# A fused feed-forward, attention, feed-forward layer on 8 cores: norms one tile on in the projections, bf16 copies of two more weights, attention's products in turn

### What does this kernel compute?

```python
def ffn(x):                                      # x: [16, T, D]
    thought = layer_norm(x)[:, -1, :] @ agg_w + agg_b          # last token only
    for _ in range(4):
        t = gelu(layer_norm(thought) @ d1_w + d1_b)            # d1_w: [2048, 8192]
        thought = thought + (t @ d2_w + d2_b)
    broadcast = (thought @ bc_w + bc_b)[:, None, :]
    gate = sigmoid(x @ gate_w + gate_b)
    return layer_norm(x + gate * broadcast) * out_gamma + out_beta

def attn(x):
    q, k, v = rms_norm(x @ Wq), rms_norm(x @ Wk), x @ Wv       # rms over the whole row
    q, k = rope(q), rope(k)
    p = softmax((q / sqrt(128)) @ k.T)                         # 4 query heads share a k, v head
    return (p @ v) @ Wo

x = x + 0.5 * ffn(norm(x)); x = x + attn(norm(x)); x = x + 0.5 * ffn(norm(x))
```

### What does the change do?

- Projections, ScalarE: the output norm of tile n+2 is applied in tile n after the attention norm, where tile n applied that of n+3 behind the squares. GpSimd: the rms scale of tile n comes before the scale of the output norm of n+3. VectorE and ScalarE: the sine tables come ahead of the first tile. SyncE: loads of tile n+3 come before the store of v.
- Wk and Wv are loaded at the end of the first stage (their buffer now lies elsewhere, and `freq` is filled at the kernel's start).
- `outer` holds four matrices: bf16 copies of Wo and the gate weights too, 16 copies in place of 8. Attention reads Wo and the last stage the gate weights from there, on SyncE's queue; before, GpSimd's queue read the fp32 weights and cast them.
- Attention, TensorE: a step's two scores, two values and two output products alternate (score, value, output, score, value, output); before, they came in pairs. ScalarE: the logarithm of a unit's key sum stands in step 5 and the exponential that inverts it in step 6; before, both in step 5.

```diff
-    outer = dint("outer", [2, D, D], BF16)
+    outer = dint("outer", [4, D, D], BF16)
...
 # SyncE, projections
                 for n in range(NT + 1):
-                    if n:
-                        store_v(n - 1)
                     if n + 3 < NT:
                         load(n + 3)
                     if n + 2 < NT:
                         store_x1(n + 2)
+                    if n:
+                        store_v(n - 1)
                     if n:
                         store_qkv(n - 1)
 # SyncE, attention
                 load_norm(1, ("ing", "inb"))
+                e.dma_start(wbig[:, :, :], outer[2].rearrange("(a p) n -> p a n", p=128)).then_inc(d_wb, 16)
                 load_x(0)
 # SyncE, last stage
                 for q in range(16):
                     store_piece(q)
+                    if q % 4 == 3:
+                        c = q // 4
+                        e.wait_ge(p_op, 4 * (NT - 4) + q + 1)
+                        e.dma_start(wbig[:, :, c * 512:(c + 1) * 512],
+                                    outer[3, :, c * 512:(c + 1) * 512].rearrange("(a p) n -> p a n", p=128)).then_inc(
+                            d_w4[c], 16)
 # GpSimd, end of the first stage and projections
+                e.wait_ge(p_win, 8 + 64 * (KSTEPS - 1) + 32 + KEPT[11] + 1)
                 e.dma_start(wkv[:, :, 0:KVW], kkv[:, :, :]).then_inc(d_wkv, 16)
                 e.dma_start(wkv[:, :, KVW:2 * KVW], vkv[:, :, :]).then_inc(d_wkv, 16)
...
-                    e.dma_start(outer[m, rows, :], w["bcw" if m else "aggw"][rows, :]).then_inc(d_outer, 16)
+                    e.dma_start(outer[m, rows, :], w[("aggw", "bcw", "ok", "gw")[m]][rows, :]).then_inc(
+                        d_outer, 16)
...
                     if n + 2 < NT:
                         ln_att(n + 2)
-                    if n + 3 < NT:
-                        ln_out(n + 3)
                     e.wait_ge(a_ss, 2 * n + 2)
...
                     e.tensor_tensor(rqk[:, sl, :], rqt[:, :], pw[:, :], ALU.pow).then_inc(g_rms, 1)
-                    if 4 <= n < 28 and n % 3 == 1:
-                        copy_outer((n - 4) // 3)
-                e.wait_ge(d_outer, 128)
+                    if n + 3 < NT:
+                        ln_out(n + 3)
+                    for i in range(16):
+                        if n == 3 + i * 25 // 16:
+                            copy_outer(i)
+                e.wait_ge(d_outer, 256)
 # GpSimd, last stage and attention
-                    e.wait_ge(p_op, 4 * (NT - 4) + 4 * c + 4)
-                    e.dma_start(wbig[:, :, c * 512:(c + 1) * 512],
-                                gwv[:, :, c * 512:(c + 1) * 512]).then_inc(d_w4[c], 16)
...
-            e.dma_start(wbig[:, :, :], okv[:, :, :]).then_inc(d_wb, 16)
 # ScalarE, projections
                         if n + 1 < NT:
                             att_norm(n + 1)
+                        if n and n + 2 < NT:
+                            out_norm(n + 2)
                         take(n, 1)
...
-                    if n + 3 < NT:
-                        out_norm(n + 3)
 # ScalarE, attention
                     if J % 8 == 5 and J >= 8:
+                        log_sum(J // 8 - 1)
+                    if J % 8 == 6 and J >= 8:
                         invert(J // 8 - 1)
 # VectorE, projections
+                tables()
                 mix(0)
...
                 mix(2)
-                tables()
 # TensorE, attention
-                    scores(2 * J)
-                    scores(2 * J + 1)
-                    if J >= LAG:
-                        values(J - LAG)
-                    if j == 4 and u:
-                        key_sum(u - 1)
-                    if u >= NH:
-                        project_out(u - NH, j)
+                    for i in range(2):
+                        scores(2 * J + i)
+                        if J >= LAG:
+                            values(J - LAG, i)
+                        if j == 4 and u and i == 0:
+                            key_sum(u - 1)
+                        if u >= NH:
+                            project_out(u - NH, j, i)
```

More of the change, by code:

```diff
@@ L369, in build_nc @@
         pw = sb("pw", [128, 2])
+        freq = sb("freq", [128, 64])
         sA = sb("sA", [128, NT, 2])
@@ L407, in sb1 @@
                 return sc.enter_context(nc.sbuf_tensor(n, s, d))
+            with ExitStack() as sc2:
+                xt = sc2.enter_context(nc.sbuf_tensor("xt", [128, 2, D], F32))
+            xtb = sb1("xtb", [128, 2, 2, 2048], BF16)
+            xfm = sb1("xfm", [128, 2, KT, 128], BF16)
+            sg = sb1("sg", [128, 2, D], BF16)
             th0 = thought_space("0", sb1, NW[0])
@@ L412, in build_nc @@
             stgb = sb1("stgb", [128, 4, 2, 2048], BF16)
-            with ExitStack() as sc2:
-                xt = sc2.enter_context(nc.sbuf_tensor("xt", [128, 2, D], F32))
-            xtb = sb1("xtb", [128, 2, 2, 2048], BF16)
             xn = sb1("xn", [128, D], BF16)
-            xfm = sb1("xfm", [128, 2, KT, 128], BF16)
-            sg = sb1("sg", [128, 2, D], BF16)
             bsel1 = sb1("bsel1", [128, 4, 2, 128], BF16)
@@ L424, in sb2 @@
                 return sc.enter_context(nc.sbuf_tensor(n, s, d))
-            freq = sb2("freq", [128, 64])
+            wkv = sb2("wkv", [128, KT, 2 * KVW], BF16)
             cosT = sb2("cosT", [128, TT, 64])
             sinT = sb2("sinT", [128, TT, 64])
-            wkv = sb2("wkv", [128, KT, 2 * KVW], BF16)
             x2t = sb2("x2t", [128, 3, D])
@@ L957, in prog_pool @@
             e.wait_ge(g_const, 8)
+            for j in range(64):
+                e.memset(freq[:, j:j + 1], float(INV_FREQ[j])).then_inc(g_tab, 1)
             def zero_consts(f):
@@ L1031, in ffn1, with proj @@
                                 qkv_[:, :, c * 512:(c + 1) * 512]).then_inc(d_gw[c], 16)
-            def proj():
+                e.wait_ge(p_win, 8 + 64 * (KSTEPS - 1) + 32 + KEPT[11] + 1)
                 e.dma_start(wkv[:, :, 0:KVW], kkv[:, :, :]).then_inc(d_wkv, 16)
                 e.dma_start(wkv[:, :, KVW:2 * KVW], vkv[:, :, :]).then_inc(d_wkv, 16)
-                for j in range(64):
-                    e.memset(freq[:, j:j + 1], float(INV_FREQ[j])).then_inc(g_tab, 1)
+            def proj():
                 e.iota(pos, pattern=[[128, TT], [0, 64]], base=0, channel_multiplier=1,
@@ L1100, in ln_out @@
                     e.wait_ge(g_l4, n + 1)
[L1102 to L1105, removed]
-                    e.wait_ge(p_op, 4 * (NT - 4) + 4 * c + 4)
-                    e.dma_start(wbig[:, :, c * 512:(c + 1) * 512],
-                                gwv[:, :, c * 512:(c + 1) * 512]).then_inc(d_w4[c], 16)
+                ln_in(0)
+                ln_in(1)
                 for n in range(NT + 1):
@@ L1229, in empty_qk @@
                     empty(("k", m), kq[:, :, (m % 4) * 128:(m % 4) * 128 + 128], 4)
[L1231 to L1234, removed]
                 e.wait_ge(v_sin, 1)
@@ L1239, in proj @@
                 e.wait_ge(a_tab, 2)
+                out_norm(0)
+                att_norm(0)
+                out_norm(1)
+                out_norm(2)
                 for n in range(NT + 1):
@@ L1275, in attend, with log_sum @@
             def attend():
-                def invert(u):
+                def log_sum(u):
                     e.wait_ge(p_sum, u + 1)
@@ L1282, in invert @@
                     e.activation(rc[:, :], pM[u % 2][:, :], AF.Ln).then_inc(a_ls, 1)
+                def invert(u):
                     e.wait_ge(a_ls, u + 1)
@@ L1299, in attend @@
                         next(chain, None)
+                log_sum(NU - 1)
                 invert(NU - 1)
@@ L1974, in proj, with project_out @@
                 turn_qk(NT - 1)
-            def project_out(i, j):
+            def project_out(i, j, half):
                 b, r = divmod(i, 16)
@@ L1980, in project_out @@
                 t = TILES[t]
+                kk = 2 * j + half
                 if r == 0:
-                    e.wait_ge(v_enc, b * 16 + 2 * j + 2)
-                if j == 0 and i == 0:
+                    e.wait_ge(v_enc, b * 16 + kk + 1)
+                if kk == 0 and i == 0:
                     e.wait_ge(d_wb, 16)
-                if j == 0 and i >= 2:
+                if kk == 0 and i >= 2:
                     e.wait_ge(v_op, i - 1)
-                if j == 0:
+                if kk == 0:
                     e.wait_ge(a_rc, min(i + 15, NU))
[L1989 to L1992, removed]
+                q = e.matmul(pM[i % 2][:, :], encT[:, b % 2, kk, t * 128:(t + 1) * 128],
+                             wbig[:, kk, c * 512:(c + 1) * 512], start=(kk == 0), stop=(kk == NH - 1))
+                if kk == NH - 1:
                     q.then_inc(p_op, 1)
@@ L2006, in scores, with values @@
                              start=True, stop=True).then_inc(p_s, 1)
-                def values(J):
+                def values(J, i):
                     u, j = divmod(J, 8)
@@ L2011, in values @@
                     sl = g % 2
```

(17 more changed lines are left out.)

### What did one profiled run look like?

How to read it: one execution, slowest core, us unless ns; L and a number is a source line. 1 busy time by engine, 2 the same in 40 slices (tenths; PEclk the granted TensorE clock), 3 DMA queues, 4 the chain that set the end, 5 groups by cost and what they waited for, 6 DMA issues and landing times.

```text
span 4826.8 us, 69256 instructions; the slowest of 8 cores (4793.6 to 4826.8 us)
## 1 busy us (share of the span) xinstructions
PE 3763.9 (78%) x20937; PEld 1583.5 (33%) x20937; DVE 2826.6 (59%) x3465; ACT 2157.9 (45%) x3286; POOL 431.5 (9%) x883
## 2 busy tenths in 40 slices
PE   1377777853432988878858999999999899979997
PEld 0133333320100444434423333333333333334443
DVE  2132222200005777777748877777878777649998
ACT  2133323200001434434447777777777777423333
POOL 1000000000001111111100000000000000013333
PEclk7688888875555999999979999999999999989999
DMA  9999999999999254544373668668668668563332
GB/s 283 245 321 326 325 331 322 336 336 340 330 292 211 96 149 143 145 153 131 123 171 130 225 227 298 250 227 294 246 242 302 219 239 310 158 137 128 135 123 105
DMA packets 216851, 1098.40 MB, mean 228 GB/s; under 512 B 18984, under 2 KB 72288, under 8 KB 107952
## 3 DMA queue, kind: packets, MB, share of 16 engines
q1 hardware_dynamic: 177024, 995.33, 59.2%
q0 software_dynamic: 34864, 65.08, 8.9%
q10 hardware_dynamic: 4608, 33.56, 2.0%
HBM read 949.26 MB, written 226.49 MB: 244 GB/s over the span
## 4 chain that ended last, share of the span: by engine, by line
PE 45%; DMA 29%; DVE 12%; ACT 5%; issue 5%; another core or an unknown queue 2%; POOL 1%; SPq 1%; DVEq 0%; ACTq 0%; POOLq 0%
PE pg L1885 10%; PE pS L2005 8%; PE pM L1990 8%; PE pO L2019 8%; DMA stg<-d2w 6%; DMA stg<-d1w 5%; PE pA L1855 4%; PE pj L1958 4%; DMA sg<-sgd 3%; DMA sgd<-sg 2%; DMA stgb<-d1bf 2%; DVE bst L1481 2%; DMA win<-d1bf 2%; DMA stgb<-d2bf 2%; DMA win<-d2bf 2%
## 5 line engine op out<-in xcount | busy, mean ns | idle before, releaser
L1294 ACT ACTIVATE pP<-pS 128x512 bf16<-128x512 f32 x2048 | 1094.8, 595 | 418.0 <-PE pS L2005 349.3
L1661 DVE TENSOR_TENSOR acc<-acc,pP 128x1024 f32<-128x1024 f32 x768 | 939.0, 1223 | 231.8 <-ACT pP L1294 201.5
L2005 PE MATMUL pS<-qr,kr 128*128 128x512 bf16 x2048 | 652.9, 389 | 122.2 <-ACT pP L1294 81.0
L2019 PE MATMUL pO<-pP,vr 128*128 128x512 bf16 x2048 | 623.6, 387 | 1.1 <-DMA vr<-vd 0.5
L1990 PE MATMUL pM<-wbig,encT 128*128 128x512 bf16 x2048 | 604.5, 387 | 18.5 <-DVE encT L1675 14.4
L1885 PE MATMUL pg<-wbig,xfm 128*128 128x512 bf16 x2048 | 504.1, 403 | 42.7 <-DMA wbig<-gw 41.8
L1885 PE MATMUL pg<-wbig,xf 128*128 128x512 bf16 x2048 | 470.3, 383 | 25.6 <-DMA wbig<-gw 25.6
L1958 PE MATMUL pj<-wbig,xf 128*128 128x512 bf16 x2048 | 478.1, 394 | 1.1 <-DVE xf L1583 1.1
L1409 DVE CAST win<-stg 128x2048 bf16<-128x2048 f32 x72 | 88.9, 1235 | 487.4 <-DMA stg<-d2w 226.5
L2005 PEld LDWEIGHTS pS<-qr,kr 128*128 128x128 bf16 x2048 | 181.5, 99 | 476.0 <-issue 336.1
L1137 ACT ACTIVATE win<-stg 128x2048 bf16<-128x2048 f32 x72 | 137.5, 1909 | 422.5 <-DMA stg<-d2w 187.0
(11 more groups left out here) (214 smaller groups left out, 3950.3 us busy)
## 6 DMA issues: line engine op xcount, KB each, us to landing
win<-d1bf SPq DMA_DIRECT2D x192, 1024.0 KB, 7.9
win<-d2bf SPq DMA_DIRECT2D x164, 1024.0 KB, 9.1
stg<-d1w SPq DMA_DIRECT2D x64, 1024.0 KB, 22.0
stg<-d2w SPq DMA_DIRECT2D x64, 1024.0 KB, 21.8
xt<-x ACTq DMA_DIRECT2D x32, 1024.0 KB, 12.4
d1bf<-win SPq DMA_DIRECT2D x32, 1024.0 KB, 24.5
d2bf<-win SPq DMA_DIRECT2D x32, 1024.0 KB, 24.7
stgb<-d1bf SPq DMA_DIRECT2D x32, 1024.0 KB, 17.1
```

The source lines that it names most:

```text
L1294: e.activation(pP[:, J % 4, i * 512:(i + 1) * 512], pS[kt % 3][:, :], AF.Exp, bias=-EXP_SHIFT, scale=1.0).then_inc(a_ex, 1)
L1661: e.tensor_tensor(acc[:, :], acc[:, :], pP[:, J % 4, :], ALU.add).then_inc(v_acc, 1)
L2005: e.matmul(pS[kt % 3][:, :], kr[:, sl, i * 128:(i + 1) * 128], qr[:, sl, :, h, :], start=True, stop=True).then_inc(p_s, 1)
L2019: q = e.matmul(pO[u % 2][:, :], vr[:, sl, kt, :], pP[:, J % 4, i * 512:(i + 1) * 512], start=(kt == 0), stop=(kt == TT - 1))
```

### How fast was the old version?

| | before |
|---|---|
| median of 3 runs | 4834.86 us |
| the profiled execution's own time | 4827.86 us |
| its span (slowest core) | 4826.8 us |
| spans of the 8 cores | 4793.6 to 4826.8 us |
| first stage, to the end of the thought chain | about 0 to 1477 us |
| Wq, Wk, Wv products, first to last start | 1517.5 to 2430.3 us |
| attention's products, first start | about 2463 us |
| last output tile before the second gate product | 4244.1 us |

### What happened to the run time?

The edit saved 2.9% of the run time.

| | before | changed |
|---|---|---|
| median of 6 runs | 4837.73 us | 4744.3 us |
| lowest run | 4831.21 us | 4662.48 us |
| ratio, interval of 95% | 1 | 0.971, [0.9636, 0.9785] |
| profiled execution's own time | 4827.86 us | 4775.89 us |

The median of all runs lies above what the ratio says, since in three of the six (the profiled one among them, on cores 2 and 3) cores of a die ran at a lower clock; the other three took 4662.48, 4710.84 and 4712.70 us. What follows is read from core 4 and from medians of the eight cores.

A forecast was written before the change was run, and what follows sets the result against it. It put most at stake in the projections, with PE (22.5 us a tile) and VectorE (22 to 23) level once waits go; 128 - 15 + 15 + 20 + 15 + 22 = 185 us, so 4650 us, range 4590 to 4730.

The forecast's parts named there:

- The norms: Projections: rms scale first and norm one tile on nearly remove two waits; 24.5 us a tile, not 28.5: 128 us.
- The doubled copies: Projections: twice as many copies work against the gain, earlier loads absorb most of it; 15 us taken back.
- The tables and the loads of Wk and Wv ahead of the first tile: Projections' start: the tables and Wk/Wv ahead of the first tile give 15 us.
- Attention's start: Attention's start: a 24.75 us queue stall beside Wo's 16 MB cast load shrinks to about 5 us: 20 us.
- Steady attention: Steady attention: PE waits 61.8 us for the exponentials; alternated products and the split logarithm remove perhaps 15 us.
- The gate weights of the last stage in bf16: Last stage: gate weights, 41.23 us on the chain with 25.6 us of PE idle, arrive in bf16: 22 us.
- The rival of the prediction: Projections: 16 copies make VectorE wait 12 us for every gate tile, 34.5 us a tile; 4955 us; slower 0.02.

### Why was the prediction right in its main cause and too low in its time?

The kernel takes 0.971 of its former time (interval 0.9636 to 0.9785). The main cause is the order of the norms in the projections: GpSimd computes the rms scale first, and ScalarE applies the output norm one tile on. With that order alone put back, the stretch from the first to the last Wq product grew from 833.6 to 944.8 us (medians of the cores) and the kernel took 0.989 of the former time. The waits that came back are the two that stood in nearly every tile: VectorE for the rms scale (4 waits in the changed kernel, 30 with the order back) and TensorE for the tile that ScalarE normalises (5 and 30).

The forecast was 4650 us, 185 us less. The lowest run came within 13 us of it (4662.48 us); the ratio of 0.971 is about 140 us. Term by term:

- The norms, forecast at 128 us (24.5 in place of 28.5 us for each of 32 token tiles): right. The old order costs 111 us with 16 copies. With 8 copies in place of 16, the new order and what else moved in the projections gave 773.7 us, 24.2 us a tile, against 911.4 us before: 137 us. In tiles without a late transfer TensorE and VectorE stand level, as forecast: 22.55 us, with TensorE busy throughout and VectorE for 21.03 us.
- The doubled copies, counted at 15 us because "loads issued earlier should absorb most of it": this step failed. They cost 60 us (833.6 against 773.7 us with 8 copies). The gate tiles and the store of v go by another queue than the copies, and both land later: 9.7 and 9.4 us in the median with 16 copies, 7.9 and 6.1 us with 8. ScalarE waited 52.3 us in 7 waits on one core for the store of v, which the change moved behind the loads. With that store in front again the stretch was only 11.4 us shorter: ScalarE's wait fell to 7.3 us, and VectorE's wait for gate tiles grew from 33.5 to 75.8 us. Which step of the path from a copy to a late gate tile sets the time was not isolated further.
- The tables and the loads of Wk and Wv ahead of the first tile, forecast at 15 us: nothing, as far as the trace shows; they were not put back alone. On one and the same core the load of Wv was issued 43 us earlier (1441.9 against 1485.3 us) but took 132 us in place of 94, and it landed 55 us after the first Wq product in both kernels (1524.5 to 1579.4 us before, 1518.2 to 1573.9 us changed). TensorE's wait for it grew from 16.9 to 26.5 us: the tile that was ready sooner only waited longer. The first Wq product itself started 8.0 us later in the median; the cause of that is open.
- Attention's start, forecast at 20 us from a stall of 24.75 us beside the load of Wo: 26.3 us. On one core TensorE's wait for the first query tiles fell from 38.2 to 12.4 us. With Wo loaded in fp32 again it was 29.7 us, and the start took 22 us more.
- Steady attention, forecast at 15 us: right in kind and mis-sized, 39.8 us. TensorE's wait for the exponentials was rightly named but is only part of it: over the whole stage it fell from 62.0 us in 57 waits to 34.8 us in 16 on one core, and its waits in all by 25 of the 45 us won there. The other 20 us lie in its busy time (1468.5 us before, 1448.7 changed, at a mean granted clock of 0.98 and 0.99); how they came about was not traced. Undoing both parts, the turn of the products and the split logarithm, gave 1557.8 us against 1520.2; undoing one, 1531.0 or 1534.8. Each hides most of the stall that the other leaves.
- The gate weights of the last stage in bf16, forecast at 22 us: 35.3 us. On one core TensorE's three waits for them, 27.6 us, are gone. Not counted was that the clock fell during them (0.67 and 0.66 in windows of 20 us): each of the three runs of products behind a wait took 2.2 to 2.5 us longer, 7 us together. The two make up the 34.7 us that this core won.

By the medians these terms add up to 171 us, 14 short of the forecast. That they come so near is in part luck: the copies cost 45 us more than counted, the tables and early loads brought none of their 15 us and the start came 8 us later, while the norms brought 10 us more and the three terms of attention and the last stage 44.

The bf16 copies of Wo and the gate weights, as a whole, gave nothing: 60 us paid in the projections, 22 + 37 = 59 us won back behind them. Without them the kernel took 0.961 and 0.969 of the former time on its chip, like the changed one. The rival of the prediction, by which VectorE would wait 12 us for a gate tile in every tile, did not come; its mechanism did. With the old order of the norms and 16 copies the gate tile was late once per copy, 16 times, 5.1 us each, and the projections took 33 us longer than before.

### What carries over to other kernels?

Where a scale that is needed at once is computed behind a norm that is needed a tile later, exchange the two, and let the engine that applies the norm do so one tile on: 111 us of 945 here. A preparatory copy is not free because the stage that hosts it is bound by an engine: compare what it delays there with what it saves, both measured (60 and 59 us here). Two small changes to one pipeline may each hide the same stall; undo them together before saying what they are worth (11 and 15 us apart, 38 us together).

### What did the runs show of the hardware?

Taking 8 of 16 copies of 2 MB out of the projections shortened the landing of a 512 KB load on another queue from 9.7 to 7.9 us in the median. Beside a copy it took far longer: a gate tile's load that started at 2078.37 us, right behind a copy's issue at 2077.7 us, took 21.93 us. The Trainium skill, "DMA: Bandwidth & Descriptors", section "Queues, rings and completion order", says that each DMA engine takes turns between the queues that have work for it. The trace fits that: the loads are on SyncE's queue, the copies on GpSimd's, and still, with the old order of the norms, there were 16 late gate tiles beside 16 copies. That it is the turns and not the memory was not tried.

In the changed kernel's profiled execution cores 2 and 3 ran the last stage at a granted clock of 0.81, between its two levels of 1.2 and 2.4 GHz, after an attention stage at 0.99, with 437 ns in the median for a product, while cores 0 and 1 of the same die stood at 1.00 with 379 ns; the stage took 630 and 523.5 us.
